# Reordering the opening of a two-layer kernel: tile turns, softplus sums, evictions and late tiles

### Which function is being tuned?

```python
# layer 0
xn = _ln(x, g_ssm, b_ssm)                      # per token, over 32 x 32
dt = softplus(einsum('bsrc,c->bsr', xn, w_dt) + b_dt)
log_a = dt * -exp(log_A)
ssm_out = scan_over_s(exp(log_a), xn) + x      # written there as a masked product
fn = _ln(ssm_out, g_ffn, b_ffn)
x = ssm_out + gelu(fn @ W1 + bb1) @ W2 + bb2   # 1024 -> 4096 -> 1024
# layer 1
std = group_norm(x, gamma, beta)
v, k, q = conv1x1(std, W) + bias               # for each of the three
a = softmax((q @ k) * 1024 ** -0.5, axis=2)
x = x + conv1x1(transpose(a) @ v, Wd) + bd
```

### What was edited?

In the opening, ScalarE takes batch 0's first decays before a copy, TensorE puts two decay broadcasts before the last tile of batch 0, and it turns batch 1's tiles 6 and 7 before more row sums. VectorE does `dt_sum(1)` two scans sooner and `dt_max(1)` three scans sooner. ScalarE's copies of batch 1 stand before the gains, and `a_low(1)` stands behind the first two `b_low`.

Between steps 1 and 4, the second norm's tiles 5 and 7 go from VectorE to GpSimd; VectorE does the evictions of steps 2 and 3 (product P1) among its own tiles, copies tile 7 (ScalarE's before) and scales one more tile; `states(1, 7)` stands a step sooner, and the sum `s2(0, 0)` stands behind the first difference of P6. Later, three bias additions and the group matmuls stand one or two steps later, and one tile's moments one step sooner.

```diff
@@ GpSimd, n == 0
-                    pool.wait_ge(z_rdy[2], T)
+                    pool.wait_ge(rs_rdy, 5)
+                    pool.wait_ge(xn1_st[1], 16 * 4)
+                    for i in (5, 7):
+                        if i == 7:
+                            pool.wait_ge(z_tp[2], 6)
+                        nc.gpsimd.tensor_scalar(late_zt(i), xs[0][:, i, :].rearrange("p (e c) -> p e c", e=2),
+                                                st[:, NORM2, RS, i:i + 1], st[:, NORM2, NB, i:i + 1], ALU.mult,
+                                                ALU.add).then_inc(z_odd, 1)
+                    pool.wait_ge(z_rdy[2], 6)
+                    pool.wait_ge(z_odd, 2)
@@ TensorE
-            token_tile(0, 7)
             decay_tile(0, 0)
             decay_tile(0, 1)
+            token_tile(0, 7)
             row_sums(0, 6)
...
+            token_tile(1, 6)
             row_sums(1, 0)
-            token_tile(1, 6)
-            row_sums(1, 1)
             token_tile(1, 7)
-            row_sums(1, 2)
-            row_sums(1, 3)
+            for i in range(1, 4):
+                row_sums(1, i)
...
                 if (gs, k) == (1, 3):
                     states(1, 6)
-                if (gs, k) == (2, 1):
                     states(1, 7)
...
-                    if gs == step(UNITS_F * (b + 1), 10):
+                    if gs == step(UNITS_F * (b + 1), 11):
...
-                    if gs == step(UNITS_F * (b + 1), 12):
+                    if gs == step(UNITS_F * (b + 1), 13):
@@ ScalarE
             softplus_l(0)
+            decay(0)
             z_copy(0, 6)
-            decay(0)
...
-            for t in range(5):
+            for t in range(4):
+                z_copy(1, t + 3)
                 gain_half(t)
-                z_copy(1, t + 3)
+            z_copy(1, 7)
+            gain_half(4)
+            gain_half(5)
             root(NORM2, 3, lo)
-            for t in range(5, T):
-                gain_half(t)
+            gain_half(6)
+            gain_half(7)
...
-                for i in range(4, T):
+                for i in range(4, 7):
                     z_copy(2, i)
                 act.wait_ge(z_ev[2], T)
-                for t in (6, 7, 2, 3):
+                for t in (7, 2, 3):
@@ VectorE
             scan(0, 3)
+            dt_sum(1)
             output(0, 1)
             gain(5)
             scan(0, 4)
             output(0, 2)
-            dt_sum(1)
+            dt_max(1)
             gain(6)
...
             output(0, 4)
-            dt_max(1)
             scan(0, 7)
...
                     norm_end(NORM2, 4, hi)
-                if gs == 2:
                     dve.wait_ge(rs_rdy, 5)
                     dve.wait_ge(xn1_st[1], 16 * 4)
-                    for i in range(4, T):
-                        z_tile(i)
+                    z_tile(4)
+                    evict(2)
+                    z_tile(6)
+                    evict(3)
+                    dve.wait_ge(z_tp[2], T)
+                    nc.vector.tensor_copy(xn[0][:, :, 7 * P:T * P],
+                                          tp[1][:].rearrange("p (t s) -> p t s", t=T)).then_inc(z_ev[2], 1)
                     dve.wait_ge(z_ev[2], T)
-                    for t in (4, 5, 0, 1):
+                    for t in (4, 5, 0, 1, 6):
                         fn_half(t, 1)
...
-                    if t < 4 and gs == step(UNITS_F, (8, 9, 10, 12)[t]):
+                    if t < 4 and gs == step(UNITS_F, (9, 11, 11, 13)[t]):
                         add_bb(t)
...
-                        if gs == step(UNITS_F * (b + 1) - 1, (11, 12, 12, 13, 13, 14, 15, 15)[i]):
+                        if gs == step(UNITS_F * (b + 1) - 1, (11, 12, 12, 13, 13, 14, 14, 15)[i]):
                             x1_moments(b, t)
...
             a_low(0)
-            a_low(1)
             dve.wait_ge(z_ev[2], 4)
             for t in range(2):
                 fn_half(t, 0)
             b_low(0, P2, 0)
             b_low(0, P2, 1)
+            a_low(1)
...
-                if gs:
+                if gs and gs not in (3, 4):
                     evict(gs - 1)
...
-                if gs == 2:
-                    second_half(gs)
                 if made:
                     b_add(n, p, h)
+                if gs == 2:
+                    sums(1)
...
                 if gs < 2:
                     second_half(gs)
-                sums(gs)
+                if gs != 1:
+                    sums(gs)
```

More of the change, by code:

```diff
@@ L282, in build @@
         rs_rdy = sem("rs_rdy")
+        z_odd = sem("z_odd")
         z_rdy = [sem(f"z_rdy{n}") for n in range(4)]
@@ L743, in token_tile @@
                     pe.wait_ge(z0_rdy, i - 3)
+                elif n == 2 and i > 4:
+                    pe.wait_ge(z_odd, 1 if i == 5 else 2) if i % 2 else pe.wait_ge(z_rdy[2], 6)
                 else:
@@ L779, in row_sums @@
                 if b and i == 4:
-                    pe.wait_ge(z_ev[2], 7)
+                    pe.wait_ge(z_ev[2], T)
                 dst = tp[0] if b and h else ps[1]
```

### What does the profiler show before the change?

How to read it: one execution, slowest core, us unless ns; L and a number is a source line. 1 busy time by engine, 2 the same in 40 slices (tenths; PEclk the granted TensorE clock), 3 DMA queues, 4 the chain that set the end, 5 groups by cost and what they waited for, 6 DMA issues and landing times.

```text
span 2284.7 us, 25816 instructions
## 1 busy us (share of the span) xinstructions
PE 2238.1 (98%) x10104; PEld 1846.1 (81%) x10104; DVE 1821.4 (80%) x1825; ACT 1164.7 (51%) x1266; POOL 160.0 (7%) x136
## 2 busy tenths in 40 slices
PE   6789999999999999999999999999999999999999
PEld 5678888888888788888888887888888888888887
DVE  8788799898778996887788779876776788767766
ACT  4565454464555454544535555347744553477442
POOL 3200000000000000000000000000010000000100
PEclk9899999999999999999999999999999999999999
DMA  4465636446475754352542664446277644462752
GB/s 168 146 138 129 166 90 142 138 123 148 122 225 129 217 133 111 91 100 68 129 112 58 182 184 111 74 111 146 40 164 202 187 111 72 113 142 43 163 142 83
DMA packets 149207, 294.29 MB, mean 129 GB/s; under 512 B 5984, under 2 KB 30560, under 8 KB 149088
## 3 DMA queue, kind: packets, MB, share of 16 engines
q0 software_dynamic: 52272, 106.96, 27.0%
q1 hardware_dynamic: 96672, 185.61, 23.1%
q10 hardware_dynamic: 144, 0.06, 0.0%
HBM read 212.92 MB, written 29.36 MB: 106 GB/s over the span
## 4 chain that ended last, share of the span: by engine, by line
PE 91%; DVE 6%; issue 2%; ACT 1%; POOL 0%; DVEq 0%; POOLq 0%; ACTq 0%
PE ps L941 88%; PE tp L735 1%; DVE ring_lo L1552 1%; PE ps L783 1%; DVE pb_lo L1552 1%; DVE pb_raw L1641 0%; DVE pb_raw L1642 0%; DVE pb_raw L1636 0%; DVE pb_raw L1635 0%; DVE pb_raw L1640 0%; DVE reg_h L1698 0%; DVE reg_f L1392 0%; DVE vs L1593 0%; DVE reg_w L1580 0%; ACT pb_hi L1150 0%
## 5 line engine op out<-in xcount | busy, mean ns | idle before, releaser
L941 PE MATMUL ps<-pb_hi,ring_hi 128*128 128x512 f32 x3136 | 972.0, 391 | 18.1 <-DVE pb_lo L1552 9.8
L941 PE MATMUL ps<-pb_lo,ring_hi 128*128 128x512 f32 x3136 | 967.0, 390 | 0.0
L941 PE MATMUL ps<-pb_hi,ring_lo 128*128 128x512 f32 x3136 | 966.8, 390 | 0.0
L941 PEld LDWEIGHTS ps<-pb_hi,ring_hi 128*128 128x128 f32 x3136 | 585.4, 188 | 145.6 <-issue 22.5
L941 PEld LDWEIGHTS ps<-pb_lo,ring_hi 128*128 128x128 f32 x3136 | 589.4, 188 | 123.4
L941 PEld LDWEIGHTS ps<-pb_hi,ring_lo 128*128 128x128 f32 x3136 | 589.2, 188 | 123.0
L1128 ACT ACTIVATE ring_hi<-reg_w 128x1024 fp32r<-128x1024 f32 x190 | 201.4, 1060 | 373.4 <-PE ps L941 316.9
L1552 DVE TENSOR_TENSOR ring_lo<-reg_w,ring_hi 128x1024 fp32r<-128x1024 f32 x192 | 234.1, 1220 | 78.4 <-ACT ring_hi L1128 78.3
L1128 ACT ACTIVATE ring_hi<-reg_h 128x1024 fp32r<-128x1024 f32 x108 | 114.7, 1062 | 285.3 <-PE ps L941 219.0
L1698 DVE TENSOR_TENSOR reg_c<-reg_c,ps 128x1024 f32<-128x1024 f32 x124 | 151.0, 1218 | 113.7 <-PE ps L941 113.6
L1150 ACT ACTIVATE pb_hi<-pb_raw 128x1024 fp32r<-128x1024 f32 x116 | 123.0, 1061 | 143.7 <-DVE pb_raw L1642 55.7
(11 more groups left out here) (198 smaller groups left out, 1619.3 us busy)
## 6 DMA issues: line engine op xcount, KB each, us to landing
reg_w<-in_L_conv_W SPq DMA_DIRECT2D x64, 1024.0 KB, 5.2
reg_w<-in_L_conv_W POOLq DMA_DIRECT2D x32, 1024.0 KB, 8.6
reg_h<-reg_h POOLq DMA_DIRECT2D x16, 1024.0 KB, 8.0
reg_f<-reg_f POOLq DMA_DIRECT2D x13, 1024.0 KB, 9.3
reg_f<-x_scratch SPq DMA_DIRECT2D x24, 512.0 KB, 6.9
reg_w<-reg_w POOLq DMA_DIRECT2D x10, 1024.0 KB, 8.4
reg_c<-reg_c POOLq DMA_DIRECT2D x9, 1024.0 KB, 8.6
x_scratch<-reg_c SPq DMA_DIRECT2D x16, 512.0 KB, 7.6
```

What stands on the lines that cost most here:

```text
L941: last = nc.tensor.matmul(ps[h][:, e * HALF:(e + 1) * HALF], w[:, e * P:(e + 1) * P], m, start=p in (P1, P5, P2) and k == 0 and i == 0, st ...
```

### How fast was the old version?

| | before |
|---|---|
| median of 3 runs | 2286.95 us |
| the profiled execution | 2286.48 us |
| its span | 2284.7 us |
| TensorE (PE) busy | 2238.1 us, 98% |
| VectorE (DVE) busy | 1821.4 us, 80% |
| ScalarE (ACT) busy | 1164.7 us |
| GpSimd (POOL) busy | 160.0 us |
| share of TensorE in the chain that ended last | 91% |
| PE busy in each 20 us from 0 to 180 | 7.74, 19.68, 11.27, 17.74, 13.49, 20.00, 15.12, 17.34, 19.13 |
| granted TensorE clock in the same stretches | 1.00, 1.00, 0.86, 0.88, 0.83, 1.00, 0.91, 1.00, 1.00 |

### Faster or slower?

About level: a run takes 0.33% less time than it did.

The changed kernel took 2278.33 us (median of 7 runs, 2277.41 to 2280.16), the kernel before 2286.05 us on the same chip (7 runs, 2285.03 to 2287.05): ratio 0.9967, 95% interval 0.9957 to 0.9976. That is 7.7 us less. The profiled spans differ by 8.0 us, 2284.7 against 2276.7.

What follows compares the result with a forecast made beforehand. TensorE was taken to bound nearly the whole kernel, but the first 170 us to be a relay between VectorE, ScalarE and TensorE. 2286.95 - 7 (first matmul) - 1 (later) = 2279 us, between 2275 and 2283.5; faster by over 0.2%: 0.81.

Steps and rivals of the forecast that it cites:

- The sum in the opening: Batch 0's second softplus sum on VectorE: completed at about 49.5 us instead of 55.49, decays and copies about 6.0 us earlier.
- VectorE's own work there: VectorE's work in the opening relay: keeps its sum, so row sums and scans come about 6 us sooner.
- The copy that is exposed by turning the last tiles ahead of the row sums: Opening, last tiles turned ahead of the row sums: exposes one more copy, a cost of about a microsecond.
- The first half's decays, taken one copy sooner: Opening, decays of the first half: give back about as much as the exposed copy costs, about a microsecond.
- One of the two low parts ahead of the first product held back: Ahead of the first product: two low parts took 2.27 us; holding one back gives another 1.1 us.
- No gain between steps 1 and 4: After the fourth step no more gain: two evictions leave the chain ahead of the fifth step, one sum enters it.
- the idle 4.11 us ahead of step 4: TensorE's idle time ahead of the fifth step: should stay within a microsecond of 4.11 us.
- A microsecond later: Later steps, waits on VectorE's low parts of 3.1 us: shifted bias additions, moments and group sums may save 1 us.
- The way to the other side, 2289 us: Slower end at about 2289 us through late turns' copies, GpSimd's full tiles and the moved sum; slower had chance 0.05.
- the forecast's rival: Late tile turns: each would wait for its copy, 4 us back, one way to end slower; slower had chance 0.05.
- GpSimd's late full tiles: Way to end slower: GpSimd's full tiles take twice the 2.2 us of its half tiles, 3 us lost.
- The moved sum's stall, two steps by 1.2 us each: Way to end slower: the sum moved behind the difference stalls two steps by 1.2 us each.

### Why was the prediction right, and where its terms were off?

The main cause of the outcome is that VectorE does batch 0's second softplus sum earlier (`dt_sum(1)` reads it, `dt_max(1)` completes it). With these two calls alone moved in the kernel before, the time fell from 2286.69 to 2281.36 us; with them alone put back in the changed kernel it rose from 2278.33 to 2284.05 us. The second cause is one step number: with tile 2's moments alone a step sooner the kernel before took 2284.60 us. The interval of that ratio (0.9983 to 1.0002) reaches 1, but the trace shows the gain: from the same step to the end it took 1634.2 us against 1636.3. The two add up to 7.4 us of the 7.7 us that were measured by the medians, and to 0.0027 of 0.0033 by the ratios. All the other moves together are worth little: the changed kernel with the sum put back, at 2284.05 us, lies 0.6 us under the kernel with the moments alone, which is inside the spread of both.

The forecast was 2279 us, from 7 us in the opening, none between steps 1 and 4, and 1 us later. The traces give 5.3, 0.4 and 2.3 us. So the total was right partly by luck: two terms missed in opposite directions.

- The sum in the opening: said to be completed at about 49.5 us, where it had been read, and to bring 6.0 us. It was completed from 50.63 us on and the decays came 4.65 us sooner in the trace. The step that failed overlooked that the read itself (0.76 us) now stands ahead of the completion, that VectorE's scaling in between took 1.01 us where it had taken 0.77, and that the completing instruction took 0.90 us where it had taken 0.69. The mechanism, TensorE's 6.08 us of idle time for a copy that waits behind the decays, was right: the wait is gone after the change and came back to the digit with the sum put back.
- VectorE's own work there: said to keep its sum. Its first scan started at 38.3 us in both kernels, its eighth at 56.21 before and 56.93 after: 0.7 us more for the same instructions.
- The copy that is exposed by turning the last tiles ahead of the row sums: said to cost about a microsecond. TensorE waits 1.21 us ahead of tile 6, and with the row sums between the tiles again, as in the old order, the stretch from tile 5's turn to the next decay broadcast was 1.1 us shorter in the trace (10.46 us against 11.56). So this order is a cost of the change, not a gain, as far as the traces show; in the medians (2278.07 and 2277.63 us with the old order, 2278.33 with the new) it isn't clear of their spread.
- The first half's decays, taken one copy sooner: said to give about as much back as that copy costs. In the profile they gave nothing to be seen (first decay broadcast on TensorE at 37.74 us before, 37.72 after), for the 16 matmuls of the first row sums took 3.11 us in the changed kernel's execution and 2.41 us before, with the same instructions. Counted from the end of those matmuls the broadcast came 0.7 us sooner.
- One of the two low parts ahead of the first product held back: said to bring 1.1 us. From the start of the low parts to that of the first product's it is 3.17 us after (81.78 to 84.95) and 4.31 us before (85.95 to 90.26): 1.1 us.
- No gain between steps 1 and 4: right to 0.4 us. With GpSimd's tiles, VectorE's copy, the evictions and the sum put back the kernel took 2279.33 us, at the same ratio to the kernel before as the changed one (0.9967), and the stretch ahead of step 4 was 15.95 us against 15.57. But the idle 4.11 us ahead of step 4 didn't stay within a microsecond, as was said: it fell by 1.47 us to 2.64, and a wait of 1.62 us stands half a step on, where 0.15 us stood, so the idle time moved rather than went. The two evictions left VectorE's chain, but the difference, the sum, ScalarE's rounding and the low parts now follow one another: VectorE waits 1.18 us for that rounding (at 127.08 us).
- A microsecond later: undersized. The gain was 2.3 us, and the forecast spread it over the bias additions, the moments and the group sums. It is the moments: two statistics of 0.6 us each less in VectorE's chain at the first unit behind each feed-forward block, 1.2 us twice. TensorE's waits on VectorE's low parts behind the opening fell from 3.1 us in six places to 1.8 in four, and to the same 1.8 in four with the moments alone moved.

The way to the other side, 2289 us, did not come: one more late turn waited, 1.21 us, for its copy where the forecast's rival had all of them wait for 4 us, and GpSimd's late full tiles took 1.73 and 1.20 us and not twice the 2.2 us of its half tiles (a mean: the four took 0.77 to 3.83 us). The moved sum's stall, two steps by 1.2 us each, shows at most in the 1.62 us half a step behind the start of step 4, which the shorter wait ahead of that step makes up for.

Why VectorE was slower in the opening can be read from the traces, though no run tests it. VectorE in the kernel before, 36 to 185 us:

```profile
46.85 0.77 DVE L1358 TENSOR_SCALAR reg_f<-reg_f,cols 128x512 f32<-128x512 f32 x1
...
55.49 0.69 DVE L1376 TENSOR_TENSOR xnat<-xnat 64x512 f32<-64x512 f32 x1
```

VectorE and GpSimd in the changed kernel, 20 to 175 us:

```profile
41.99 0.54 DVE L1371 TENSOR_SCALAR reg_f<-reg_f,cols 128x512 f32<-128x512 f32 x1
...
47.75 1.01 DVE L1371 TENSOR_SCALAR reg_f<-reg_f,cols 128x512 f32<-128x512 f32 x1
...
49.93 0.67 DVE L1411 TENSOR_TENSOR reg_c<-tp,reg_c 128x512 f32<-128x512 f32 x1
50.63 0.90 DVE L1389 TENSOR_TENSOR xnat<-xnat 64x512 f32<-64x512 f32 x1
51.56 1.32 DVE L1371 TENSOR_SCALAR reg_f<-reg_f,cols 128x512 f32<-128x512 f32 x1
...
54.64 0.54 DVE L1371 TENSOR_SCALAR reg_f<-reg_f,cols 128x512 f32<-128x512 f32 x1
...
42.18 10.43 POOL L672 TENSOR_SCALAR zt<-reg_w,st 128x1024 f32<-128x1024 f32 x8 [8.61 <-DVE st L1355]
```

In the changed kernel the scalings take 0.54 us at the start of GpSimd's eight tiles and behind them, and 0.77, 1.01 and 1.32 us while these run (42.18 to 52.61 us). The completing sum, which reads two SBUF operands, took 0.90 us among them and 0.69 us before the change, behind them; the addition that reads one operand from PSUM stays at 0.66 to 0.69. The Trainium skill, in "SBUF — State Buffer", section "Who interferes with whom", says that VectorE's scalings in their two-port mode, and its operations with two SBUF inputs beside a GpSimd instruction that reads SBUF, contend with GpSimd, and those with at most one SBUF input outside that mode don't. The three durations agree with it. With the two calls put back, the completing sum came behind GpSimd's tiles again and took 0.69 us. No run took GpSimd's tiles away, so that they are the cause is argued, not shown.

### What carries over to other kernels?

Where an engine works in order, find the one result that another engine's whole queue stands behind, and count what must run ahead of it in the new order, its own first half among that. A large block of moved work can leave a chain as long as it was, here 0.4 us for the evictions, tiles and copies, while a single number that takes two small statistics out of a chain at each of two places brought 2.1 us in the trace. When two instruction orders differ by a microsecond, compare the stretch between two instructions in both traces, not the starts.

### What did the runs show of the hardware beyond that?

The same TensorE instructions took different times in different executions, by as much as some of the moves are worth. The 16 matmuls of the first row sums took 1.96 to 3.12 us in eight profiles, and nothing ahead of them on TensorE differs between the kernels; the granted clock reads 1.00 over 19 to 23 us in all eight, so what differed there stays open.

Elsewhere the granted clock shows the difference. Behind an idle time of 1.95 us (before 54.20 us), the granted clock over 55 to 60 us was 0.66 in the changed kernel, a mean of its levels of 0.50 (1.2 GHz) and 1.00 (2.4 GHz), and the turns of tiles 3 and 4 took 1.44 and 1.68 us; with the sum alone moved, behind the same 1.95 us, it was 1.00 and the turns took 1.07 and 1.06 us. Behind the idle 5.4 to 6.5 us ahead of step 0 the granted clock was 0.50 and the first pair of matmuls took 1.19 us in every profile, against 0.71 us and less in the second half of that step. Over the fifth microsecond of the step the granted clock was 0.94 to 1.00 in seven profiles, the kernel before among them, and 0.50 with the sum alone moved, where step 0 has the same order as before. The Trainium skill, in "TensorE: Matmul & The Clock Gate", section "What's actually happening", calls the point at which the clock rises variable from run to run of one kernel; the 1.00 and the 0.50 for the same order agree.
